# A decoder layer in one kernel: the order of calls on each engine, written out for four stretches of iterations instead of one

**Profiler page.** How to read it: one execution, slowest core, us unless ns; L and a number is a source line. 1 busy time by engine, 2 the same in 40 slices (tenths; PEclk the granted TensorE clock), 3 DMA queues, 4 the chain that set the end, 5 groups by cost and what they waited for, 6 DMA issues and landing times.

```text
span 759.1 us, 15584 instructions
## 1 busy us (share of the span) xinstructions
PE 630.1 (83%) x5411; PEld 460.9 (61%) x5411; DVE 538.6 (71%) x1197; ACT 407.5 (54%) x751; POOL 472.7 (62%) x618
## 2 busy tenths in 40 slices
PE   3485979999999998897988979898998888899940
PEld 2462426575765756465564648575756677899940
DVE  8474577888878887877878866868677463666528
ACT  1115555656576564554745574766566633455524
POOL 1110252767768687786876845767677777676655
PEclk9676889999999998899989999999999998999975
DMA  4456557586784964726436475747324395498328
GB/s 170 91 122 223 123 154 175 159 216 141 209 199 139 224 153 107 185 64 162 102 96 151 144 193 157 178 153 184 104 78 155 122 305 169 148 316 294 100 81 268
DMA packets 103918, 123.61 MB, mean 163 GB/s; under 512 B 10102, under 2 KB 79870, under 8 KB 103841
## 3 DMA queue, kind: packets, MB, share of 16 engines
q1 hardware_dynamic: 98432, 113.76, 54.1%
q0 software_dynamic: 4544, 8.47, 3.3%
q10 hardware_dynamic: 864, 0.39, 0.2%
HBM read 74.76 MB, written 48.35 MB: 162 GB/s over the span
## 4 chain that ended last, share of the span: by engine, by line
PE 47%; DVE 21%; issue 8%; POOL 7%; DMA 6%; ACT 6%; SPq 3%; ACTq 0%; DVEq 0%; POOLq 0%
PE small L645 9%; DVE max_a L1130 7%; PE small L577 6%; PE sums L496 6%; PE big L342 3%; DMA k_stack<-parts_dram 3%; PE big L482 3%; PE big L344 3%; PE big L343 3%; DVE fold_w L1378 2%; PE small L563 2%; DVE buffer L1201 2%; PE big L458 2%; POOL buffer L1571 1%; ACT key_or_y L760 1%
## 5 line engine op out<-in xcount | busy, mean ns | idle before, releaser
L1130 DVE TENSOR_REDUCE max_a<-big 128x4 f32<-128x1024 f32 x100 | 119.2, 1218 | 52.1 <-PE big L458 52.1
L851 ACT ACTIVATE probs<-big 128x1024 f32<-128x1024 f32 x112 | 108.5, 1031 | 63.8 <-PE big L482 63.6
L1579 POOL TENSOR_TENSOR buffer<-buffer,rec_b 128x1024 f32<-128x1024 f32 x32 | 60.9, 1905 | 65.7 <-DVE rec_b L1221 65.7
L1616 POOL DMA_INDIRECT xs_dram<-xn,slots x64 | 64.9, 1015 | 50.0 <-DVE slots L1290 35.4
L496 PE MATMUL sums<-probs,v_cols 128*32 128x256 f32 x1024 | 84.9, 405 | 3.4 <-DVE max_a L1130 3.1
L1571 POOL TENSOR_TENSOR buffer<-buffer,max_b 128x1024 f32<-128x1024 f32 x32 | 61.0, 1905 | 29.4 <-DVE max_b L1205 29.2
L577 PE MATMUL small<-buffer 128*128 128x128 f32 x512 | 62.9, 282 | 0.9 <-DVE buffer L1230 0.9
L577 PEld LDWEIGHTS small<-buffer 128*128 128x128 f32 x512 | 60.1, 196 | 4.1 <-issue 4.0
L645 PE MATMUL small<-setup_or_hidden 128*128 128x128 f32 x432 | 55.6, 283 | 3.0 <-ACT setup_or_hidden L913 1.1
L645 PEld LDWEIGHTS small<-setup_or_hidden 128*128 128x128 f32 x432 | 51.9, 197 | 5.9 <-ACT setup_or_hidden L913 3.4
L458 PE MATMUL big<-k_stack,q_stack 48*128 48x256 bf16 x400 | 41.4, 287 | 13.6 <-DMA k_stack<-parts_dram 11.1
(11 more groups left out here) (280 smaller groups left out, 1792.7 us busy)
## 6 DMA issues: line engine op xcount, KB each, us to landing
fold_gh<-w_dram SPq DMA_DIRECT2D x18, 512.0 KB
setup_or_hidden<-w SPq DMA_DIRECT2D x27, 322.0 KB
buffer<-a_all SPq DMA_DIRECT2D x16, 512.0 KB, 6.1
buffer<-u_all SPq DMA_DIRECT2D x16, 512.0 KB, 6.6
u_all<-buffer SPq DMA_DIRECT2D x30, 256.0 KB, 3.8
parts_dram<-parts SPq DMA_DIRECT2D x32, 192.0 KB, 2.4
q_stack<-parts_dram SPq DMA_DIRECT2D x32, 192.0 KB, 4.9
k_stack<-parts_dram SPq DMA_DIRECT2D x32, 192.0 KB, 5.6
```

Source lines behind the costliest of these rows:

```text
L851: eng.activation(probs[u % NPROB][:, :, :].rearrange("p h s -> p (h s)"), big.at("key", b, u)[:, :], ACT.Exp, scale=SCALE_A).then_inc(sem[ ...
L1130: eng.tensor_reduce(max_a[:, m, h0:h0 + 4].rearrange("p (a half) -> p half a", half=2), big.at("max", b, u)[:, :].rearrange("p (half a t) ...
L1579: eng.tensor_tensor(s_b[:, m, :, :], s_b[:, m, :, :], rec_b[:, m, :].unsqueeze(2).to_broadcast([P, NX, T2]), ALU.mult).then_inc(sem["p_b"], 1)
L1616: eng.indirect_dma_start(xs_dram, bass.IndirectOffsetOnAxis(ap=slots[:, b, at:at + 1], axis=0), xn3[b % 2][:, m, :], None, bounds_check=NE ...
```

**Old kernel.**

- time, median of 3: 759.87 us (757.27 to 760.54)
- the profiled execution: its time, its span: 761.09 us, 759.1 us
- TensorE matmul busy: 630.1 us (83%)
- VectorE busy: 538.6 us (71%)
- ScalarE busy: 407.5 us (54%)
- GpSimd busy: 472.7 us (62%)
- granted TensorE clock, mean: 0.917
- chain that ended last: PE 47%, DVE 21%, issue 8%, POOL 7%, DMA 6%, ACT 6%

**Reference program.**

```python
x = x + _L0_attn_ref(_layernorm(x), W_q, W_k, W_v, W_out)        # 16 batches x 256 x 128, 16 heads of 8
x = x + _L0_xattn_ref(_layernorm(x), ctx, ctx, mask, Wq, ...)    # 64 context rows, 16 heads of 64
x = x + _L0_ffn_ref(_layernorm(x), w_router, w1, b1, w2, b2)     # 8 experts, 512 hidden, top 2
...
scores = jnp.einsum('bhsd,bhtd->bhst', q, k) / jnp.sqrt(jnp.float32(D_K))
attn = jax.nn.softmax(scores, axis=-1)
...
topk_values, topk_indices = jax.lax.top_k(router_logits, TOP_K)
for e in range(E):
    h1 = jax.nn.gelu(flat @ w1[e].T + b1[e], approximate=False)
    mixed = mixed + cw[:, e:e + 1] * (h1 @ w2[e].T + b2[e])
```

**Patch.** No call is added or removed. The one loop of each program becomes four loops, for `j` in -6 to -1, 0 to 4, 5 to 9 and 10 to 15 (five for SyncE, with iteration 9 by itself), each with its own sequence of the same calls; calls that do nothing in a stretch (tiles ahead of iteration 10, for example) are not written there. After the loop a few calls change places. Among what moves: GpSimd's `split_w1`, last in the iteration before, now stands between `scatter` and `split_rest`, and `weigh_experts`, which stood ahead of `split_rest`, comes last in iterations 0 to 9; SyncE issues `load_stacks` right after `store_parts` in iterations 5 to 8, where `store_w1` stood between them; `warm(bb, "turn_p")` moves on TensorE from behind the first `turn_p` to ahead of `route` in iterations 5 to 9. VectorE's short operations whose operands both lie in SBUF (`split_max`, `invert_sums`, `norm_a`, `any_keep` among them) get other places beside GpSimd's long element-wise ones. The sequences of the stretch from 5 to 9 are shown for TensorE, VectorE and SyncE, and those from 0 on for GpSimd; ScalarE's are cut.

```diff
     def tensor_program(eng):
...
-        for j in range(-6, NB):
...
+        for j in range(5, 10):
+            l, a, bb, d, c = j + 4, j + 2, j + 1, j, j - 1
+            t = [tile_at(j, k) for k in range(5)]
+            turn_x3(d - 1)
+            warm(bb, "turn_x2")
+            turn_attn(bb)
+            turn_max(a)
+            project(bb)
+            warm(bb, "turn_p")
+            route(c)
+            turn_x(l)
+            rank(c)
+            max_scores(a + 1, 0)
+            turn_p(d, 0)
+            turn_x2(bb)
+            turn_p(d, 1)
+            key_scores(a, 0)
+            turn_p(d, 2)
+            turn_p(d, 3)
+            cross_scores(bb, 0)
+            qk(l)
+            key_scores(a, 1)
+            max_scores(a + 1, 1)
+            cross_scores(bb, 1)
+            key_scores(a, 2)
+            max_scores(a + 1, 2)
+            cross_out(d)
+            max_scores(a + 1, 3)
+            key_scores(a, 3)
+            times_v(a, 0)
+            times_v(a, 1)
+            key_scores(a, 4)
+            times_v(a, 2)
+            key_scores(a, 5)
+            times_v(a, 3)
+            key_scores(a, 6)
+            times_v(a, 4)
+            key_scores(a, 7)
+            values(a + 1)
+            max_scores(a + 1, 4)
+            times_v(a, 5)
+            max_scores(a + 1, 5)
+            times_v(a, 6)
+            times_v(a, 7)
+            max_scores(a + 1, 6)
+            turn_o(bb + 1)
+            max_scores(a + 1, 7)
...
     def vector_program(eng):
...
-        for j in range(-6, NB):
...
+        for j in range(5, 10):
+            l, a, bb, d, c = j + 4, j + 2, j + 1, j, j - 1
+            t = [tile_at(j, k) for k in range(5)]
+            max_keep(a, 6)
+            normalise(bb)
+            max_keep(a, 7)
+            sum_p(d, 1)
+            split_max(a)
+            invert_sums(d)
+            residual(bb)
+            choose(c)
+            split_xt(l)
+            give_slots(c)
             split_x2(bb)
             keep_p(d, 1)
-            place_rows(t[1])
-            place_rows(t[2])
-            keep_y(t[2])
-            for n in UNITS.get(j, ())[1:2]:
-                value_keep(n)
+            max_keep(a + 1, 0)
+            keep_p(d, 3)
             norm_a(l + 1)
-            place_rows(t[3])
-            keep_y(t[3])
-            keep_y(t[4])
-            keep_p(d, 3)
             masked(d + 1, 0)
             max_keep(a + 1, 1)
             rest_qk(l)
             masked(d + 1, 1)
             max_keep(a + 1, 2)
             max_keep(a + 1, 3)
-            if j == -4:
-                keep_fold(2)
-                keep_fold(3)
-                keep_value_bias()
+            sum_p(d + 1, 0)
+            cross_residual(d)
+            any_keep(bb)
+            max_keep(a + 1, 4)
+            max_keep(a + 1, 5)
...
     def gpsimd_program(eng):
...
-        for j in range(-6, NB):
+        for j in range(0, 5):
+            l, a, bb, d, c = j + 4, j + 2, j + 1, j, j - 1
+            t = [tile_at(j - 1, k) for k in range(5)]
             mask_keep(bb)
-            send_back(t[1])
+            weigh_p(d, 0)
+            add_bo(bb)
+            weigh_p(d, 1)
+            root_b(bb, 0)
+            rest_a(bb)
+            scatter(c)
+            for e in SPLIT.get(j, ()):
+                split_w1(e)
+            sub_max(d + 1, 0)
+            sub_max(d + 1, 1)
+            root_a(l + 1)
+            split_rest(l)
+            name_tokens(c + 2)
+            root_b(d, 1)
+            weigh_experts(c)
+        for j in range(5, 10):
+            l, a, bb, d, c = j + 4, j + 2, j + 1, j, j - 1
+            t = [tile_at(j - 1, k) for k in range(5)]
+            mask_keep(bb)
+            rest_a(bb)
             weigh_p(d, 0)
             root_b(bb, 0)
             weigh_p(d, 1)
             scatter(c)
+            sub_max(d + 1, 0)
+            for e in SPLIT.get(j, ()):
+                split_w1(e)
+            split_rest(l)
+            sub_max(d + 1, 1)
+            name_tokens(c + 2)
+            add_bo(bb)
+            root_a(l + 1)
+            root_b(d, 1)
             weigh_experts(c)
+        for j in range(10, NB):
+            l, a, bb, d, c = j + 4, j + 2, j + 1, j, j - 1
+            t = [tile_at(j - 1, k) for k in range(5)]
+            rest_a(bb)
+            mask_keep(bb)
+            send_back(t[0])
+            add_bo(bb)
+            root_b(bb, 0)
+            weigh_p(d, 0)
+            weigh_p(d, 1)
+            weigh_experts(c)
+            scatter(c)
+            send_back(t[1])
             sub_max(d + 1, 0)
+            split_rest(l)
             send_back(t[2])
-            send_back(t[3])
-            split_rest(l)
-            send_back(t[4])
+            sub_max(d + 1, 1)
+            root_b(d, 1)
             name_tokens(c + 2)
             root_a(l + 1)
-            sub_max(d + 1, 1)
-            add_bo(bb)
-            root_b(d, 1)
-            for e in SPLIT.get(j, ()):
-                split_w1(e)
         t, f = ([tile_at(j, k) for k in range(max(5, BESIDE[j]))] for j in (NB - 1, NB))
         send_back(t[0])
         send_back(t[1])
         scatter(NB - 1)
+        send_back(t[2])
         weigh_experts(NB - 1)
-        send_back(t[2])
         send_back(t[3])
         send_back(t[4])
...
     def sync_program(eng):
...
-        for j in range(-6, NB):
...
+        for j in range(5, 9):
+            l, a, bb, d, c = j + 4, j + 2, j + 1, j, j - 1
+            t = [tile_at(j, k) for k in range(5)]
+            load_x(l + 1)
+            for e in SPLIT.get(j, ()):
+                load_w1(e)
+            load_keys(bb + 1)
+            store_parts(l)
+            load_stacks(l)
+            load_values(d + 1)
+            for e in SPLIT.get(j, ()):
+                store_w1(e)
...
```

More of the change, by code:

```diff
@@ new lines, in tensor_program @@
+        for j in range(10, NB):
+            l, a, bb, d, c = j + 4, j + 2, j + 1, j, j - 1
+            t = [tile_at(j, k) for k in range(5)]
+            turn_s(t[0])
+            turn_s(t[1])
+            turn_attn(bb)
+            up(t[0])
+            turn_x3(d - 1)
+            turn_s(t[2])
+            project(bb)
+            up(t[1])
+            route(c)
+            turn_max(a)
+            up(t[2])
+            turn_x(l)
+            down(t[0])
+            rank(c)
+            turn_p(d, 0)
+            max_scores(a + 1, 0)
+            down(t[1])
+            turn_x2(bb)
+            key_scores(a, 0)
+            turn_p(d, 1)
+            max_scores(a + 1, 1)
+            turn_p(d, 2)
+            down(t[2])
+            key_scores(a, 1)
+            turn_p(d, 3)
+            cross_scores(bb, 0)
+            qk(l)
+            cross_scores(bb, 1)
+            key_scores(a, 2)
+            max_scores(a + 1, 2)
+            cross_out(d)
+            max_scores(a + 1, 3)
+            times_v(a, 0)
+            key_scores(a, 3)
+            times_v(a, 1)
+            key_scores(a, 4)
+            times_v(a, 2)
+            key_scores(a, 5)
+            times_v(a, 3)
+            key_scores(a, 6)
+            times_v(a, 4)
+            key_scores(a, 7)
+            max_scores(a + 1, 4)
+            times_v(a, 5)
+            max_scores(a + 1, 5)
+            times_v(a, 6)
+            times_v(a, 7)
+            max_scores(a + 1, 6)
@@ L734, in tensor_program @@
         up(f[0])
+        up(f[1])
         turn_x3(NB - 1)
         route(NB - 1)
-        up(f[1])
         turn_s(f[2])
@@ L929, in scalar_program @@
                     key_keep(n)
+            keep_max(a)
+            keep_attn_t(bb)
+            for n in UNITS.get(j, ())[0:1]:
+                key_keep(n)
+            apply_x2(bb)
+            keep_xt(l)
+            keep_x2t(bb)
+            for n in UNITS.get(j, ())[1:2]:
+                key_keep(n)
+            part_qk(l)
+            exp_a(a, 0)
+            exp_a(a, 1)
+            exp_a(a, 2)
+            exp_a(a, 3)
+            exp_a(a, 4)
+            keep_a(bb + 1)
+            exp_b(d + 1, 0)
+            exp_a(a, 5)
+            exp_a(a, 6)
+        for j in range(0, 5):
+            l, a, bb, d, c = j + 4, j + 2, j + 1, j, j - 1
+            t = [tile_at(j, k) for k in range(5)]
             exp_a(a - 1, 7)
@@ L951, in scalar_program @@
             keep_p(d, 0)
-            gelu(t[2])
             keep_x2t(bb)
-            gelu(t[3])
+            keep_p(d, 2)
+            part_qk(l)
+            exp_a(a, 0)
+            exp_a(a, 1)
+            exp_b(d + 1, 0)
+            exp_a(a, 2)
+            keep_a(bb + 1)
+            exp_a(a, 3)
+            exp_a(a, 4)
+            exp_a(a, 5)
+            exp_a(a, 6)
+        for j in range(5, 10):
+            l, a, bb, d, c = j + 4, j + 2, j + 1, j, j - 1
+            t = [tile_at(j, k) for k in range(5)]
+            exp_a(a - 1, 7)
+            exp_b(d, 1)
+            keep_o(bb)
+            keep_v(a)
+            apply_x3(d - 1)
+            keep_attn_t(bb)
+            keep_x3t(d - 1)
+            apply_a(l)
+            keep_max(a)
+            keep_xt(l)
```

(179 more changed lines are left out.)

153 lines of the change are left out of this document (75 added, 78 removed).

**After the run.** Change in run time: +0.69%.

The changed kernel takes 764.03 us (median of 9 runs, 761.77 to 769.34) against 758.88 us of the kernel before (median of 9, 757.27 to 762.69) beside it: ratio 1.0069, 95% interval 1.0041 to 1.0096. It is slower by 0.7%, about 5 us. The profiled execution took 764.03 us, its span is 762.0 us. In its page the busy times differ little from those before (TensorE 628.9 us, VectorE 544.8, which is 6.2 more, ScalarE 404.4, GpSimd 472.9).

A forecast was written before the change was run, and what follows sets the result against it. TensorE, 83% busy, was taken to set the pace, so only waits could go; 8 us (iterations 5 to 9), 1.5 us (0 to 4) and 2.4 us (10 to 15) made 12 us, giving 748 us, between 736 and 760 us.

The forecast's parts named there:

- Iterations 0 to 4: In iterations 0 to 4, GpSimd's order moves the parts, the queue's order is kept: 0.3 us gained each, 1.5 us.
- the step on the DMA: Iterations 5 to 8: stack loads follow the stores of the parts, start 2 to 3 us sooner, removing the 1.97 us wait.
- the sum: Iterations 5 to 9: about 2.6 us possible each, 1.6 counted because VectorE takes over as the limit, 8 us in all.
- The unused matmuls: Iterations 5 to 8: 8 matmuls of 2.06 us leave the place behind the stack wait for an existing 0.61 us wait.
- Iterations 10 to 15: In iterations 10 to 15, a gain of about 0.4 us each, 2.4 us in all.
- The start and the part behind the loop: Ahead of and behind the loop: the start and the 133 us after the loop stay as they are.
- Nothing for keeping VectorE's and GpSimd's operations apart: VectorE's small operations: no common stretching beside GpSimd's in the rows read, so no gain counted.
- The way to the other side: Iterations 0 to 4, 10 to 15: stacks 2 us later, 11 x 1 us of waits, 763 us; slower by over 0.5%: 0.12.

**Why the prediction was wrong.**

The prediction said 748 us, 1.6% faster; the kernel is 0.7% slower, 764.03 us against 758.88 us. **The main cause is the new order in iterations 0 to 4:** with the old order put back there alone the kernel took 756.58 us against 758.6 us (ratio 0.9957 instead of 1.0069). It costs 8.2 us from the first to the sixth `cross_out` in the traces (171.8 us instead of 163.6). The new order from iteration 10 on gained more than was forecast, and the rest lost more.

- **Iterations 0 to 4: 1.5 us were to be gained, 8.2 were lost.** This step failed. It credited 0.3 us per iteration with only the parts, their store and their loads in view, and took the rest of the order to be as good as the old one. In the traces four things came too late. The third `key_scores` and its exponential stand behind `cross_out`, and `values` behind `turn_o`: together 13.70 us instead of 12.35 from the start of `cross_out` to the last maxima, 0.90 for the first and 0.45 for the second. The scaling of x3 stands behind the key copy (TensorE waits 0.89 us in each of the iterations 1 to 4). The copy `keep_p(d, 1)` stands behind an addition of 1.23 us, which in iteration 2 waits 0.81 us for a store of 256 KB (TensorE waits 1.3 us in all, 4.1 or 4.9 once another wait is taken away). With the part of these iterations from the cross scores on put back, and the two other calls moved, the five iterations took 161.9 us instead of 171.8 and the kernel 749.80 us, 0.9% under the kernel before. The gain over the changed kernel is not all from this stretch: the trace of this run is also 2.3 us shorter ahead of the first `cross_out` and 3.9 behind that of iteration 9, where the order is the same. The costs do not add up: with the part from the cross scores on put back alone the five iterations still took 169.7 us, as TensorE then waited 4.1 us for `keep_p`, and with the part ahead of it put back alone 166.8 us.
- **Iterations 5 to 9: the step on the DMA was right, the sum was not.** The loads of the stacks were to follow the stores at once and a wait of 1.97 us to go in each iteration. They do follow, 1.7 us behind instead of 5.4, and the wait is gone from iteration 6 on (1.20 us are left in iteration 5, whose loads iteration 4 issued in the old place). But the 1.97 us had been read in iteration 5 alone. In iterations 6 to 9, where the earlier loads can help, the kernel before waits 0.57, 1.07, 0.26 and 0 us, so 1.9 us of this wait were there to win, and not 2.0 in each iteration. And the four iterations from 5 to 9 take 131.0 us instead of 127.8 (129.0 to 132.1 in the other traces with this order). `turn_max` now stands ahead of `project`, so that TensorE waits 2.00 us for the split maxima instead of 1.1, the ranking waits up to 0.98 us for the choice of experts, a `key_scores` 0.69 us for the score buffer that VectorE frees, and 12.79 us follow the start of `cross_out` instead of 12.35. The diff showed these calls in their new places, and the sum had no price for them.
- **The unused matmuls.** They were to fill a wait instead of holding up work. They do, in 1.20 us at the full 2.4 GHz (granted clock 1.00) instead of 2.06 us at the half (0.50). The low clock went elsewhere: eight transposes that took 1.27 to 1.44 us now take 1.97 us, almost all at 1.2 GHz (0.51), and the mean granted clock of the stretch fell from 0.91 to 0.88. The Trainium skill ("TensorE: Matmul & The Clock Gate", What's actually happening) has TensorE's clock set by how busy it was just before; the trace agrees in that the half clock comes after the 2.00 us and 0.98 us of waiting, though the matmuls between them still run at 1.00.
- **Iterations 10 to 15: the right sign, four to five times too small.** 2.4 us were forecast, 12.2 came, or 9.6 up to the end of the span, and this stretch alone in the old kernel made it 748.61 us against 758.6 us. The step that failed is its size, for which no row of this stretch was given. The kernel before held a wait of 2.70 us for the stacks in iteration 10, with an expert tile's matmuls behind it, at the half clock in 3.78 us instead of 1.95. These are 4.5 us of the gain; the rest was not taken apart.
- **The start and the part behind the loop were to stay:** nothing clear moved. They took 1.1 and 2.6 us more, but the start took 136.2 to 141.8 us in the traces with the new order (137.3 before), and what follows the last `cross_out` is 119 us instead of 122.5 wherever the stretch ahead of it took 202 us instead of 198. On TensorE the last `cross_out` starts 119.9 us before the end, so the part behind the loop is shorter than the 133 us that were named.
- **Nothing for keeping VectorE's and GpSimd's operations apart:** right for iterations 0 to 9 as far as `max_rest` shows, which takes 191 to 194 ns in both kernels. Later the new order has more such collisions and not fewer, see the last section.
- **The way to the other side** was named as stacks that land 2 us later in iterations 0 to 4 and 10 to 15. For the first of the two it was the right stretch and the wrong mechanism: TensorE waits for no stack there, nor from iteration 10 on.

These rows show the late gain, TensorE in iteration 10, before and after:

```profile
453.06 0.61 PE L458 MATMUL big<-k_stack,q_stack 48*128 48x256 bf16 x4 [2.70 <-DMA k_stack<-parts_dram]
453.60 3.78 PE L645 MATMUL small<-setup_or_hidden 128*128 128x128 f32 x16
```

```profile
462.78 1.95 PE L645 MATMUL small<-setup_or_hidden 128*128 128x128 f32 x16
```

**What to carry to other kernels.**

When every engine gets a new fixed order, price each stretch by itself and each call that moves across a long one, not only the chain that you had in view: cut both traces at one recurring operation, and the sum of +8.2, +3.2 and -12.2 us shows at once what a change of 0.7% hides. Compare more than one trace of the same order before you believe a small difference: two neighbouring stretches traded 4 us between executions here (198.2 and 122.5 us, or 202.3 and 119.0). An order is shared: a call moved back on one or two engines met a buffer that a third frees later, and 764 us became 777 us. Waits of nearly equal length stand behind each other, so take them away together before you call one of them harmless. And a wait read in one iteration is not yet a gain in each: 1.97 us in one were 0.57, 1.07, 0.26 and 0 us in the next four.

**What the runs showed of the hardware.**

A tiny operation of VectorE with two operands in SBUF can last until GpSimd's beside it ends. `place_rows` (128x2 elements) has a median of 213 ns in both kernels. Of the 27 that read `fold_gh`, three took 1.63 to 1.83 us in the changed kernel and two 0.74 and 0.90 us in the kernel before. Timeline of VectorE, GpSimd and TensorE in iteration 10 of the changed kernel:

```profile
464.58 1.63 DVE L1566 SCALAR_TENSOR_TENSOR places<-fold_gh,expert_f 128x2 uint32<-128x2 f32 x1
```

```profile
462.43 3.76 POOL L1873 TENSOR_TENSOR buffer<-buffer,rec_b 128x1024 f32<-128x1024 f32 x2
```

```profile
466.69 0.63 PE L563 MATMUL small<-ident,buffer 128*128 128x128 f32 x4 [1.49 <-DVE key_or_y L1599]
```

It ends at 466.21 us, when GpSimd's second operation ends (466.19), and TensorE waits 1.49 us for the next operation of VectorE, which stands behind it. An operation of VectorE with one operand in PSUM does not show this: the one that makes x2 (line 1394) takes 414 to 425 ns in all its 16 places, and in five of them the same operation of GpSimd runs beside it. The Trainium skill ("SBUF — State Buffer", SBUF: two separate sides) has VectorE and GpSimd share a pair of ports that one of them holds for a whole instruction; the trace agrees, with 1.63 us where 0.21 is the rule.
